# A later split of one piece of x, and products of ones on TensorE in the opening of a two-layer attention and MLP kernel

### What is the reference?

```python
x = x + _L0_xattn_ref(_layernorm(x), ctx, Wq, bq, Wk, bk)   # softmax(q k^T) over ctx, one head of 128
x = x + _L0_ffn_ref(_layernorm(x), weight, bias)            # weight rounded to -1, 0, 1 times mean(|weight|)
x = x + _L1_xattn_ref(_layernorm(x), ctx, mask, Wq, Wk, Wv, Wo)   # 16 heads of 128, 8 key/value heads
x = x + _L1_ffn_ref(_layernorm(x), w_gate, w_up, w_down)    # silu gate, 2 of 4 kept, hidden 2048
```

```python
query = einsum('bnc,dc->bnd', ctx, Wq) + bq;  key = einsum('bnc,dc->bnd', ctx, Wk) + bk
attention = softmax(einsum('bnd,bmd->bnm', query, key))
x_m = einsum('bln,bmn->blm', logits, attention)
```

### What does the change do?

The constants of the products of ones are written by GpSimd in its first two steps, and TensorE now waits for these two at its start, and for the identity matrix behind the new first step. A new step IDLE n multiplies ones by ones n times (float32, 128x128 by 128x128) into PSUM bank 6, which nothing reads before it is written again. It stands once with 14 products ahead of everything, three times in the opening (2, 3 and 6 products), and once with 4 in the first pair's AT steps. The split of the second half of x's first batch moves from behind the second score tile to behind the first batch's last normalisation. An empty line is added too.

```diff
     return [
-        ("CTS", 0), ("CTS", 1), ("XS", 0, 0, 2), *k0, *k1, e0[0], e0[1], ("XS", 0, 1, 0), e0[2], r0[0], e0[3], r0[1],
-        ("ST", 0, 0), r0[2], e1[0], r0[3], ("ST", 0, 1), e1[1], ("ST", 0, 2), e1[2], ("ST", 0, 3), r1[0], e1[3],
-        *r1[1:],
+        ("IDLE", 14), ("CTS", 0), ("CTS", 1), ("XS", 0, 0, 2), *k0, *k1, e0[0], e0[1], e0[2], r0[0], e0[3], r0[1],
+        ("ST", 0, 0), r0[2], e1[0], r0[3], ("XS", 0, 1, 0), ("ST", 0, 1), e1[1], ("IDLE", 2), ("ST", 0, 2), e1[2], ("IDLE", 3),
+        ("ST", 0, 3), r1[0], e1[3], *r1[1:], ("IDLE", 6),
     ]
...
+    idle = [("IDLE", 4)] if first else []
...
-        *at[0], ("XP", 0), *opening, xm[0][0], ...
+        at[0][0], at[0][1], *idle, at[0][2], at[0][3], ("XP", 0), *opening, xm[0][0], ...
...
-            pe.wait_ge(ident_done, 4)
+            pe.wait_ge(ident_done, 2)
...
-                    if op == "CTS":
+                    if op == "IDLE":
+                        for k in range(e[1]):
+                            nc.tensor.matmul(bank[6][:, 0:P], ones[:, :], ones[:, :], start=True, stop=True)
+                    elif op == "CTS":
+                        if pair == 0:
+                            pe.wait_ge(ident_done, 4)
                         made["ct", e[1]] = at["cs"] + 1
```

More of the change, by code:

```diff
@@ L100, in first_layers_order @@
     return [
-        *at[0], ("XP", 0), *opening, xm[0][0], st[0][0], xm[0][1], *summed, at[1][0], at[1][1], st[0][1], xm[0][2], *ternary[0:1],
+        at[0][0], at[0][1], *idle, at[0][2], at[0][3], ("XP", 0), *opening, xm[0][0], st[0][0], xm[0][1], *summed, at[1][0], at[1][1], st[0][1], xm[0][2], *ternary[0:1],
         at[1][2], at[1][3], st[0][2], *ternary[1:2], *before, xm[0][3], st[0][3], ("LN", 0), *behind, xm[1][0],
@@ L185 @@
 MOVES = {
-    "MASK": {"step": 1}, "LN": {"xn": NT}, "XP": {"xp": NT}, "BIAS": {"biased": 1},
+    "IDLE": {}, "MASK": {"step": 1}, "LN": {"xn": NT}, "XP": {"xp": NT}, "BIAS": {"biased": 1},
     "W0_ABS": {"total": 1}, "W0_SUM": {"pj": 1, "step": 2}, "TERNARY": {"step": 1, "tern": 1},
```

### Where does the old version spend its time?

One profiled execution on the slowest core, in us unless ns is written; L12 is line 12 of the kernel. 1 busy time (PEld: TensorE's weight loads), 2 busy tenths in 40 slices (PEclk: granted clock), 3 DMA queues, 4 the chain that ended last, 5 costly groups with the idle time before them and its releaser, 6 DMA issues.

```text
span 1601.2 us, 22756 instructions
## 1 busy us (share of the span) xinstructions
PE 1569.1 (98%) x7650; PEld 1296.8 (81%) x7650; DVE 943.7 (59%) x2013; ACT 771.4 (48%) x1480; POOL 605.9 (38%) x568
## 2 busy tenths in 40 slices
PE   6999999999999999999999999999999999999998
PEld 5878888888888788888877788888888888888886
DVE  6866666656666564445567666665666574535533
ACT  6565555555555532332346655555555554432321
POOL 4523323332333353442444433333332341742632
PEclk9999999999999999999999999999999999999999
DMA  4001001010000220210230000100100010210201
GB/s 177 35 17 37 30 3 36 30 36 0 30 14 22 72 79 1 79 65 15 82 135 17 18 19 31 37 1 30 36 18 12 14 64 29 79 45 35 65 0 53
DMA packets 20067, 64.00 MB, mean 40 GB/s; under 512 B 2064, under 2 KB 2576, under 8 KB 19856
## 3 DMA queue, kind: packets, MB, share of 16 engines
q1 hardware_dynamic: 19696, 61.61, 11.6%
q10 hardware_dynamic: 288, 1.31, 0.2%
HBM read 58.72 MB, written 4.19 MB: 39 GB/s over the span
## 4 chain that ended last, share of the span: by engine, by line
PE 88%; DVE 5%; ACT 3%; POOL 2%; issue 1%; DMA 0%; POOLq 0%; DVEq 0%; ACTq 0%
PE bank L659 59%; PE bank L791 11%; PE bank L828 10%; PE bank L678 8%; PE bank L754 1%; ACT xn L910 1%; POOL x L595 1%; DVE prob L1072 1%; DVE area L981 1%; DVE xn L1129 1%; ACT area L890 0%; POOL prob L607 0%; ACT prob L872 0%; POOL area L623 0%; ACT v_all L890 0%
## 5 line engine op out<-in xcount | busy, mean ns | idle before, releaser
L659 PE MATMUL bank<-xt,area 128*128 128x512 f32 x2304 | 538.0, 390 | 1.8 <-DVE prob L1107 1.4
L659 PE MATMUL bank<-area 128*128 128x512 f32 (+1 forms) x2160 | 530.2, 383 | 3.9 <-DVE area L981 1.4
L659 PEld LDWEIGHTS bank<-xt,area 128*128 128x128 f32 x2304 | 431.5, 188 | 92.8 <-DVE prob L1107 2.2
L659 PEld LDWEIGHTS bank<-area 128*128 128x128 f32 x2160 | 361.9, 189 | 62.3 <-DVE area L981 2.3
L607 POOL TENSOR_SCALAR prob<-prob,srec,any_valid 128x512 f32<-128x512 f32 x256 | 195.6, 769 | 482.7 <-DVE srec L1082 480.7
L981 DVE TENSOR_TENSOR area<-bank,area 128x512 fp32r<-128x512 f32 x368 | 251.3, 690 | 187.7 <-ACT area L890 159.5
L618 POOL TENSOR_TENSOR area<-raw,area 128x512 fp32r<-128x512 f32 (+2 forms) x136 | 220.7, 1635 | 176.2 <-ACT area L947 175.7
L872 ACT ACTIVATE prob<-prob,smin 128x512 f32<-128x512 f32 x256 | 185.0, 723 | 173.2 <-DVE smin L1072 173.1
L791 PE MATMUL bank<-area,v_all 128*128 128x512 f32 x768 | 217.9, 393 | 0.9 <-DVE area L981 0.9
L890 ACT ACTIVATE area<-bank 128x512 fp32r<-128x512 f32 x272 | 159.4, 589 | 99.6 <-PE bank L678 99.5
L623 POOL TENSOR_TENSOR area<-prob,area 128x512 fp32r<-128x512 f32 x64 | 110.7, 1758 | 237.5 <-ACT area L962 237.5
(11 more groups left out here) (77 smaller groups left out, 1043.6 us busy)
## 6 DMA issues: line engine op xcount, KB each, us to landing
raw<-in_L_ffn_w_gate_up SPq DMA_DIRECT2D x32, 512.0 KB, 3.6
raw<-in_L_xattn_Wqk SPq DMA_DIRECT2D x16, 640.0 KB, 3.9
raw<-in_L_xattn_Wo SPq DMA_DIRECT2D x16, 512.0 KB, 3.6
raw<-in_L_ffn_w_down SPq DMA_DIRECT2D x16, 512.0 KB, 3.6
raw<-in_x_cols SPq DMA_DIRECT2D x8, 512.0 KB, 6.4
x<-in_x SPq DMA_DIRECT2D x4, 1024.0 KB, 8.1
out<-x SPq DMA_DIRECT2D x8, 512.0 KB, 2.8
raw<-in_ctx_cols SPq DMA_DIRECT2D x4, 512.0 KB, 3.8
```

Source lines behind the costliest of these rows:

```text
L659: last = nc.tensor.matmul(dst, w, m, start=(k, i) == (0, 0), stop=(k, i) == (len(pairs) - 1, 2))
```

### What were the times without the change?

| what | value |
| --- | --- |
| time, median of 3 | 1601.92 us (1601.74 to 1602.26) |
| profiled execution | 1602.98 us, span 1601.2 us |
| TensorE matmul busy | 1569.1 us (98%) |
| VectorE busy | 943.7 us (59%) |
| ScalarE busy | 771.4 us (48%) |
| GpSimd busy | 605.9 us (38%) |
| TensorE busy from 0 to 5 us / 20 to 25 us / 25 to 30 us | 0 / 2.35 / 3.07 us |

### What was expected?

The prediction took TensorE at half rate twice in the opening, with evictions and VectorE's own work keeping part of the gain. Its terms 1.9 + 0.1 + 2.3 = 4.3 us off 1601.9 gave 1597.6 us, range 1595.6 to 1600.0.

### Did it help?

Run time stayed within half a per cent, down by 0.18%.

The changed kernel takes 1599.41 us (median of 19, 1598.85 to 1601.10) against 1602.46 us (median of 19, 1601.74 to 1603.87) of the kernel before: 3.05 us less, or just under 0.2%; ratio 0.9982, 95% interval 0.9975 to 0.9989. Its profiled execution took 1599.24 us with a span of 1597.4 us; that of before had 1602.98 and 1601.2 us.

The account below looks back on a forecast made before the run.

Parts of the forecast that it names:

- The likeliest case: Whole kernel: faster by over 0.2%, chance 0.74; within 0.2% was given 0.22 and slower 0.04.
- The start: First 24 matmuls: 14 products of ones raise TensorE's clock, saving 3.0 us, of which 1.9 us counted after evictions between projections.
- The moved split: First normalisations: GpSimd freed for 2.40 us, transposes 4 to 5 us earlier, but evictions wait on ScalarE; 0.1 us counted.
- The kept clock: Opening's transposes and attention outputs: 15 later products save 0.9 and 1.8 us; VectorE keeps about 0.4, leaving 2.3 us.
- second and third term: Opening: 0.1 us from moving the split of x, and 2.3 us from later products holding TensorE's clock up.
- a clock that falls all the same: Opening: if later products do not hold TensorE's clock up, 2.0 us of gain remain and the time is 1599.9 us.
- The slower side: Clock still falls around 27 us; later products push scores and transposes back beyond the start's win: 1605.5 us; slower 0.04.

### Why was the prediction right in direction and range, and too large in size?

The forecast was 1597.6 us (1595.6 to 1600.0), 4.3 us less than 1601.9; measured were 1599.41 us and 3.05 us less. The likeliest case named, faster by over 0.2% (0.74), was missed by a little: the time came out in the band within 0.2%, which had been given 0.22.

**The main cause is TensorE's clock in the opening.** In the kernel before it runs at half its rate (1.2 instead of 2.4 GHz) in two places, at its first matmuls, after having stood still from the start, and again from 26.8 to 33.6 us by the granted clock. Ahead of that fall it had stood idle for 2.47 us, done 1.09 us of transposes and gone idle again:

```profile
25.39 1.09 PE L678 MATMUL bank<-ident,prob 128*128 128x128 f32 x8 [2.47 <-POOL prob L604]
```

With 14 products of ones at the start alone, the kernel took 1.41 us less, and the 24 projections 2.99 + 3.00 us instead of 8.76 us. With the 15 later products alone it took 1.38 us less by the medians (0.8 us by the ratio), and the 24 matmuls of the first attention outputs 5.70 us instead of 7.57 us. With both and the split in its old place 2.80 of the 3.05 us were there. The Trainium skill says in "TensorE: Matmul & The Clock Gate", section "What's actually happening", that the default state is throttled and that activity releases it; the traces agree, 8.76 us against 5.97 us for the same matmuls behind products that nobody reads.

**The start, forecast 1.9 us: right in size.** The forecast was that TensorE wins 3.0 us and that evictions of its two banks keep part of it. The 24 projections are 2.8 us shorter, and a gap of 0.84 us opens between them. From the first projection to the first exponential the kernel took 10.96 us and now 9.02 us, 1.94 us less; the first operands came 0.20 us later in this trace, so the lead at the first exponential is 1.74 us. The gap is more than two banks taking turns: ScalarE splits a piece of x ahead of the first eviction. In the four kernels with the first products this split began 1.29, 1.43, 1.43 and 1.58 us behind the first projection, and the gap was 0.84, 0.94, 0.95 and 1.11 us; no run takes the split away from there, so this cause is read from the traces alone.

**The moved split, forecast 0.1 us: too small.** That GpSimd's 2.40 us would not come through was right: with the split moved alone the transposes began at 21.75 us instead of 25.39 us, and TensorE then stood 3.56 us for the eviction. What I left out is that the split's first half is 1.05 us of ScalarE between the first two exponentials, for which VectorE stood 0.61 us. With the split put back in the changed kernel the first transposed tile was evicted at 25.07 us instead of 24.18 us, of which 0.16 us came from earlier. That makes 0.7 us in the trace. In the medians moving the split is worth 0.57 us alone, 0.68 us on top of the first products, 0.25 us on top of both and nothing (-0.07 us) on top of the later ones; none of these is clear of noise.

**The kept clock, forecast 2.3 us: too large, and this is the term of the sum that was mis-sized most, with the moved split.** From the first evicted tile to the first normalised rows the lead grew by 1.67 us, from 2.48 to 4.15 us. The transposes gave 0.7 us and not 0.9 (1.25 us, where I had taken 1.07). The outputs became 1.84 us shorter as counted, but VectorE's own line (mask, four statistics) reached the first output only at 32.71 us and covered about 0.85 us of it; I had allowed it 0.4 us. The forecast for a clock that falls all the same, 2.0 us less, came out closely: with the 15 later products left out the clock fell and the kernel was 2.09 us faster than before.

**The sum.** In the two traces the opening leads by 4.15 us, close to the 4.3 us forecast, since the errors of the second and third term cancel. The medians give less than that, because I took one execution of the kernel before for all. Its profiled execution took 1602.98 us and the median is 1602.46 us; that of after is 0.17 us under its median. These are 0.7 us of the 1.1 us that are missing between 4.15 and 3.05 us. (The three executions that the forecast time starts from had a median of 1601.92 us, which is 0.54 us under that of the 19; this puts the forecast time still lower.) One thing that varies is when the clock first rises: executions without the first products took 7.75, 8.74 and 8.76 us for the same 24 projections. The other 0.4 us are lost between 46 us and the end (lead 4.15 us, spans 3.8 us apart); it goes little by little, and no run isolates it.

**The slower side.** The rival was that the clock falls all the same and the later products only push work back. It was priced at 1605.5 us, and nothing of it shows. The later products did push work back: the first transposes, forecast to start 4 to 5 us earlier than at 25.39 us, began at 22.60 us, and at 20.94 us with these products left out. But the eviction that follows stood on ScalarE behind the exponentials until 24.18 us and 24.24 us, so nothing waited for them. With the later products alone the way from the first exponential to that eviction took 8.53 us, 8.54 us in the kernel before, and the clock stayed at 1.00 from 26 to 30 us.

### What carries over to other kernels?

At a start where TensorE waits for its first operands, the pace of its first matmuls (365 ns each here, 239 ns later) tells whether the clock is still low; products of constants in the wait then raised it at no cost. In a stretch with gaps like those here (2.47 us or, with the split moved, 3.56 us between short work) they can hold it up, and they cost nothing as long as what they push back is not what the next engine waits for (the first transposes here began 1.66 us later, and nothing waited for them). What half rate costs is read at the engine that takes the result (here VectorE covered nearly half of what the outputs won), and what moving a step frees is to be followed on every engine that does a part of it, not only on the one where the step is longest. A single profile is one execution: its time against the median of all runs tells how far its rows stand for the kernel.

### What did the runs show that I had not expected?

**The windows' clock is 1.00 where the matmuls say half.** About the first 14 projections of the kernel before run at half rate, but the windows show:

```profile
7.16:10.16 3.00, 3.00 (x7) 1.00 0.98 345
10.16:13.16 3.00, 3.00 (x8) 1.00 1.01 410
13.16:16.16 3.00, 3.00 (x13) 1.00 1.04 389
```

Seven, eight and then thirteen matmuls in equal windows (one that crosses a border is counted in both, so the first two hold 14), at 1.00 each time. At such a start the pace is the witness, not the window's clock.

**A second place where the clock can fall.** The second pair of batches has an opening of its own, with no products of ones. In the profiled executions of two kernels the clock fell there, that with the split moved and the later products and that with the later products alone; in the other six, the kernel before among them, it stayed at 1.00. TensorE with the split moved and the later products, timeline and a window:

```profile
814.83 1.06 PE L680 MATMUL bank<-ident,prob 128*128 128x128 f32 x8 [0.83 <-POOL prob L606]
816.93 1.71 PE L680 MATMUL bank<-ident,prob 128*128 128x128 f32 x8 [1.04 <-DVE area L988]
818.29 6.90 PE L661 MATMUL bank<-area,xt 128*128 128x512 f32 x24
```

```profile
818.00:819.00 1.00, 1.00 (x5) 0.90 (x5) 0.68 (x1) 0.62 (x2) 0.31 (x2) 0.50 0.19 25
```

The same stretch of the changed kernel:

```profile
813.57 1.06 PE L680 MATMUL bank<-ident,prob 128*128 128x128 f32 x8 [0.83 <-POOL prob L606]
815.67 1.25 PE L680 MATMUL bank<-ident,prob 128*128 128x128 f32 x8 [1.04 <-DVE area L988]
816.68 5.74 PE L661 MATMUL bank<-area,xt 128*128 128x512 f32 x24
```

The idle times ahead are the same (0.83 and 1.04 us), and yet one clock fell and the other did not: the distance between the two kernels grows from 1.26 us at the first of these rows to 2.77 us at the end of the outputs, so the fall costs 1.5 us. The Trainium skill says in "TensorE: Matmul & The Clock Gate", section "What's actually happening", that the point where the clock rises varies, as the chip's watching does not start with the kernel. The 24 first projections agree, with 7.75 to 8.76 us in the same code. That the fall in the second opening varies for the same reason is likely, but no run isolates it.

**Why the times of one kernel stand in two groups.** The granted clock, averaged over a whole execution, is on record for every run. In the four kernels that hold the later products an average of 1.000 leaves no room for such a fall, and it sorts the executions:

| kernel | executions, time and average granted clock |
| --- | --- |
| split and later products | 6 from 1599.72 to 1601.36 us at 1.000; 5 from 1601.95 to 1602.82 us at 0.998 or 0.999 |
| later products only | 7 from 1600.68 to 1601.53 us at 1.000; 4 from 1602.86 to 1603.33 us at 0.998 or 0.999 |
| first and later products | 10 from 1599.57 to 1599.95 us at 1.000; 1 of 1601.30 us at 0.999 |
| all three (the change) | 13 from 1598.85 to 1599.84 us, nine of them at 1.000 and four at 0.999; 6 from 1600.45 to 1601.10 us at 0.998 or 0.999 |

The two traces with the fall in the second opening are of the slower groups (1601.98 and 1603.18 us), and the medians of the two groups lie 1.5 to 2.2 us apart, where the fall cost 1.5 us. So a fall that comes in some executions and not in others is the likely cause of both groups, in the changed kernel too. Of its six slower executions no trace was taken, and four of its faster ones read 0.999 as well, so for it this is not shown. What products of ones in the second opening would bring stays open.
